# Graph attention over 8192 nodes: a 512-byte read of the adjacency at the head of ScalarE's DMA queue, and W asked for after the last adjacency block

## The diff under test

ScalarE's queue starts with a new transfer of 128 words (512 bytes) from row 0 of adjacency block 0 into a tile of its own, which nothing reads; piece 0 of x comes behind it on the same queue. The transfer of W leaves its place ahead of block 32 on SyncE's queue and comes after block 63. SyncE waits for the small read before the first store.

```diff
+        first_touch = sb("first_touch", [1, P], I32)
...
+        s_touch = sem("adjacency_touched")
...
-                if i == NB // 2:
-                    sp.dma_start(w_in[:, :], W).then_inc(s_w, 16)
                 if i == ADJ_SLOTS:
                     sp.wait_ge(s_wts, 1)
                 if i >= ADJ_SLOTS:
                     sp.wait_ge(s_mask, i - ADJ_SLOTS + 1)
                 sp.dma_start(adj[:, i % ADJ_SLOTS, :], adjT[i, :, :]).then_inc(s_adj[i % ADJ_SLOTS], 16)
+            sp.dma_start(w_in[:, :], W).then_inc(s_w, 16)
 
             rows = out.rearrange("(p t) d -> p t d", t=T)
+            sp.wait_ge(s_touch, 16)
             for n, (lo, hi) in enumerate(UNITS):
...
         def _(act):
 
+            act.dma_start(first_touch[:, :], adjT[0, 0:1, 0:P]).then_inc(s_touch, 16)
             act.dma_start(x_all[:, 0:X_PIECES[0][2], :], x[0, :, :, :]).then_inc(s_x[0], 16)
             nc.scalar.preload_act_table_set("natural_log_exp_and_others")
```

## The computation

```python
def gnn(h, adj, W, a):                       # h: 8192x128, adj: 8192x8192 int32
    Wh = h @ W
    a1, a2 = a[:128], a[128:]
    e = leaky_relu((Wh @ a2)[:, None] + (Wh @ a1)[None, :], negative_slope=0.2)
    scores = where(adj > 0, e, -1e9)
    return elu(softmax(scores, axis=1) @ Wh)
x = layernorm(x + gnn(x, adj, W, a), axis=-1)
```

## Baseline

| | before |
|---|---|
| time, median of 2 runs | 145.09 us (145.02 to 145.15) |
| profiled execution: time; span of the slowest core | 145.55 us; 143.7 us |
| spans of the 8 cores | 142.4 to 143.7 us, granted clock 0.976 to 0.986 |
| busy: PE, DVE, ACT, POOL | 130.1, 117.6, 106.6, 53.5 us |
| chain that ended last: DMA, DVE, PE, ACT | 49%, 17%, 13%, 12% |
| ScalarE's masks waiting for adjacency, 11 to 100 us | 15.4 us in 20 waits |
| VectorE's weights waiting for masks, 11 to 100 us | 10.3 us in 15 waits |
| W: issue; landing | at 49.9 us; 17.0 us later |
| first use of W by TensorE | weights at 128.4 us |
| last use of SyncE's queue for adjacency | an issue at 105.6 us |

### Profiler output for the unedited kernel

The page is one execution under the profiler, slowest core; times in us unless marked ns, Lnnn a source line. Parts: engine busy times, 40 slices in busy tenths (PEclk is TensorE's granted clock), DMA queues, the critical chain, the costliest instruction groups (busy, mean ns, idle before and its releaser), DMA issues.

```text
span 143.7 us, 3224 instructions; the slowest of 8 cores (142.4 to 143.7 us)
## 1 busy us (share of the span) xinstructions
PE 130.1 (91%) x1104; PEld 126.7 (88%) x1104; DVE 117.6 (82%) x276; ACT 106.6 (74%) x239; POOL 53.5 (37%) x45
## 2 busy tenths in 40 slices
PE   7888999999999999999999999999998999899410
PEld 7758999998999998999998999999998999799300
DVE  0679999799997777996789997969989689938782
ACT  3349796768899477789768899766999999113592
POOL 2000005100297933095943077943059993000000
PEclk9999999999999999999999999999999999999975
DMA  4999999999999999999999999999999994000022
GB/s 104 245 310 330 339 329 312 343 331 333 348 328 273 263 311 323 318 340 321 342 338 334 336 330 291 322 298 355 342 318 332 349 354 157 0 0 7 0 73 73
DMA packets 12545, 38.62 MB, mean 269 GB/s; under 512 B 1392, under 2 KB 2288, under 8 KB 12528
## 3 DMA queue, kind: packets, MB, share of 16 engines
q1 hardware_dynamic: 12384, 38.15, 82.4%
q10 hardware_dynamic: 144, 0.26, 0.5%
HBM read 37.88 MB, written 0.52 MB: 267 GB/s over the span
## 4 chain that ended last, share of the span: by engine, by line
DMA 49%; DVE 17%; PE 13%; ACT 12%; issue 7%; ACTq 0%; DVEq 0%
DMA adj<-adjT 49%; ACT mask L398 6%; DVE wts L553 5%; DVE wts L561 5%; PE acc_a L738 5%; PE acc_b L738 3%; ACT z_all L415 3%; PE acc_b L724 2%; DVE dot L529 2%; PE r_ps L763 1%; DVE stats L658 1%; ACT ln_var L473 1%; DVE x_all L651 1%; PE acc_a L807 1%; ACT x_all L481 1%
## 5 line engine op out<-in xcount | busy, mean ns | idle before, releaser
L398 ACT ACTIVATE mask<-adj 128x512 bf16<-128x512 int32 (+1 forms) x114 | 70.7, 665 | 16.6 <-DMA adj<-adjT 16.1
L553 DVE SCALAR_TENSOR_TENSOR wts<-r_ps,u,mask 128x512 f32<-128x512 f32 x104 | 72.0, 745 | 10.8 <-ACT mask L398 10.6
L738 PE MATMUL acc_b<-z_all,wts 128*128 128x129 f32 x608 | 71.0, 276 | 1.8 <-DVE wts L553 0.9
L738 PEld LDWEIGHTS acc_b<-z_all,wts 128*128 128x128 f32 x608 | 69.2, 192 | 2.7 <-issue 2.0
L738 PE MATMUL acc_a<-z_all,wts 128*128 128x129 f32 x416 | 48.3, 276 | 1.2 <-ACT z_all L415 0.5
L738 PEld LDWEIGHTS acc_a<-z_all,wts 128*128 128x128 f32 x416 | 47.2, 192 | 1.9 <-issue 0.9
L415 ACT ACTIVATE z_all<-x_all,z_all 128x128 f32<-128x128 f32 x64 | 24.2, 388 | 0.0
L305 POOL TENSOR_TENSOR x_acc<-x_acc,x_all 128x512 f32<-128x512 f32 x14 | 17.9, 1278 | 15.4 <-DVE b_arg L547 14.6
L561 DVE SCALAR_TENSOR_TENSOR wts<-r_ps,u,mask 128x512 f32<-128x512 f32 x24 | 16.4, 745 | 2.3 <-ACT mask L398 1.8
L314 POOL TENSOR_TENSOR dot<-x_all,k_key 128x512 f32<-128x512 f32 x9 | 11.5, 1275 | 11.7 <-DVE sk L523 11.7
L324 POOL TENSOR_TENSOR z_all<-z_all,f 128x1032 f32<-128x1032 f32 x5 | 9.5, 1907 | 13.1 <-DVE b_arg L547 13.0
(11 more groups left out here) (71 smaller groups left out, 65.0 us busy)
## 6 DMA issues: line engine op xcount, KB each, us to landing
adj<-adjT SPq DMA_DIRECT2D x64, 512.0 KB, 17.8
x_all<-x SPq DMA_DIRECT2D x15, 256.0 KB, 17.6
out<-x_all SPq DMA_DIRECT2D x3, 128.0 KB, 1.9
x_all<-x ACTq DMA_DIRECT2D x1, 256.0 KB, 3.5
out<-x_all SPq DMA_DIRECT2D x2, 64.0 KB, 2.0
wa_t<-WTa SPq DMA_DIRECT2D x1, 65.0 KB, 3.2
w_in<-W SPq DMA_DIRECT2D x1, 64.0 KB, 17.0
```

Source lines behind the costliest of these rows:

```text
L398: return nc.scalar.activation(mask[:, i % MASK_SLOTS, lo:hi], adj[:, i % ADJ_SLOTS, lo:hi], ACT.Relu, scale=OPEN)
L553: return nc.vector.scalar_tensor_tensor(out=wts[:, i % W_SLOTS, lo:hi], in0=r[:, lo:hi], scalar=u[:, i:i + 1], in1=mask[:, i % MASK_SLOTS, ...
L738: return nc.tensor.matmul(acc(c, t), lhs, z_all[:, j, :], start=j == START[c] and place(c, t)[2] == 0, stop=j == END[c] - 1, skip_group_ch ...
```

## Forecast, written ahead of the run

The adjacency stream bounds the kernel from 12 to about 103 us, then ScalarE to 122 us. Gains of 0.6 and 0.2 us give 144.3 us at best; with the hole credited a little over half, 144.6 us, range 143.8 to 145.5.

## Timing with the edit

Run time went up by 1.5%.

| | before | changed |
|---|---|---|
| time, median | 145.12 us (10 runs) | 147.42 us (11 runs) |
| ratio, 95% interval | 1 | 1.0151 (1.0125 to 1.0176) |
| profiled execution: time; span of the slowest core | 145.55; 143.7 us | 149.6; 147.7 us |
| spans of the 8 cores | 142.4 to 143.7 us | 142.0 to 147.7 us |

The kernel became slower by 1.5%, some 2.2 us; the range of the prediction ended at 145.5 us.

The account below looks back on a forecast made before the run.

Parts of the forecast that it names:

- hole of 0.6 us: Between x and the first adjacency, engines almost empty for two 0.3 us slices; an early small read saves up to 0.6 us.
- 0.2 us for W: Mid-stream: moving W behind block 63 frees 64 KB, 0.2 us at 340 GB/s; W still lands well before use at 128 us.
- 0.96 us of slack: At the head: piece 0 lands at 4.24 us, is wanted at 5.20 us; one more issue of about 0.4 us fits.
- The rival that was named: At the head: piece 0 queues behind slow first adjacency access, lands 0.4 + 0.6 us or more later; time 145.5 us.
- Whatever makes the whole stream earlier should reach the end: Adjacency stream bounds 12 to about 103 us, then ScalarE to 122 us; an earlier stream gains nearly in full.

Follow-up runs that it names:

- run 220: Not a follow-up run: the 220 products TensorE ran in the kernel before, against 226 from 60 to 85 us in the changed kernel.

## Looking back

### Why the prediction was wrong

**What was predicted.** 144.6 us, from two gains (a hole of 0.6 us at the head of the adjacency stream, 0.2 us for W) and a cost of nothing, because piece 0 of x, issued 0.4 us later, was to land 0.4 us later, within 0.96 us of slack. Measured: 147.42 us, slower by 1.5% (1.3 to 1.8%).

**The main cause.** The 512-byte read holds ScalarE's queue for about 0.5 us, so piece 0 of x is issued at 1.27 us instead of 0.74 us, just behind piece 1 on SyncE's queue, and lands 5.7 to 10 us into the run instead of 3.6 to 5.5 us. TensorE waits for it, and on some cores runs at half its clock after the wait. That the late issue makes the loss is shown without the read: with ScalarE only waiting, so that piece 0 went out at 1.31 us, the kernel took 147.54 us, ratio 1.0163 (1.0132 to 1.0194), the loss of the change. With the same read behind piece 0 it took 144.98 us. Whether the place behind piece 1 or the later moment does it is not told apart, as no run moved piece 1.

**The step that failed: "so 0.4 us fits into 0.96 us of slack".** The step was that piece 0, issued later by one short issue (0.4 us forecast, 0.50 to 0.53 us measured), lands later by as much. It took the time from issue to landing, 3.5 us, as a constant, and from one core: before, it was 2.9 to 4.8 us, which left 0.4 to 1.6 us until the first score (the first use of x), core by core. In the changed kernel it was 4.5 to 8.7 us. Before, on core 2, piece 0 shared the engines with `wa_t` (the 65 KB for the key vector, on SyncE's queue) from about 1.8 us on and had 0.24 of its 0.26 MB by 3.5 us. After, SyncE's queue had the engines nearly to itself at first (144 packets up to 2.5 us on core 2, against the 2 of the small read): `wa_t` landed 1.8 to 2.6 us after its issue instead of 2.7 to 4.4 us, and piece 1 came next. On the worst core 16 packets of that queue then took 1.73 us each, while ScalarE's queue moved nothing. The Trainium skill's page "DMA: Bandwidth & Descriptors", section "Queues, rings and completion order", says that the queues of SyncE and ScalarE lie on the same 16 engines, each of which takes turns between the queues that have work; the traces agree, in the packets of both queues that ran side by side before (83 and 61 between 2.5 and 3.5 us).

**The rival that was named had the right victim and the wrong reason and size.** It let piece 0 queue behind a slow first access to the adjacency, for 145.5 us. Whose bytes are read does not matter: 512 bytes of the tensor with W transposed and a, in the same place, gave 147.7 us, of x 147.64 us.

**What was not in the sum at all: TensorE's clock.** While it waits for x, TensorE has nothing to do after its two idle products (multiplications whose result nobody reads), on the slowest core from 6.1 to 10.1 us. On some cores it came back at half its clock: granted 0.50, that is 1.2 GHz, from 11 to 15 us on the slowest core; a transpose took 421 ns instead of 272 ns and the query products 3.62 instead of 1.88 us. Two cores with the first score at 7.3 us show its worth: the one at full clock began its products at 13.1 us and ended with a span of 143.2 us, the other began at 15.2 us and needed 145.0 us. The Trainium skill's page "TensorE: Matmul & The Clock Gate", Part 1, says that the array runs at 1.2 or 2.4 GHz by how busy it has lately been; the slowest core agrees, with a granted 0.50 after it stood still from 6.1 to 10.1 us.

With the 512 bytes taken from x, two cores began their query products within 0.01 us of each other; these took 1.88 and 3.62 us, and the spans were 143.1 and 144.9 us. Over the 24 cores of the three kernels that lost as much (512 bytes of x, 512 bytes of W's tensor, no read but piece 0 issued at 1.31 us), the nine whose query products took 1.88 us had spans of 142.3 to 143.9 us, the fifteen others 143.9 to 145.9 us. With 9 idle products instead of 2, x about as late, the kernel took 146.49 us, ratio 1.0072 (1.0037 to 1.0108), where the change had 1.0151: half of the loss came back. The other half stayed with the query products at 1.88 to 1.96 us on every core: the four cores with first scores at 7.7 to 8.1 us still had spans of 143.6 to 144.8 us.

**The hole of 0.6 us did not close.** With the small read behind piece 0, where x is not disturbed, the DMA rate still falls to 27 GB/s for 0.3 us before the adjacency flows, as it does without the read (14 GB/s), and both kernels have the same ratio, 0.9968. Whether it belongs to the adjacency at all is not shown.

**W costs nothing, as forecast.** A gain of 0.2 us was forecast; W's move alone gave a ratio of 0.9968 (0.9936 to 1.0000), up to 0.9 us and perhaps nothing.

**Where the late start went.** "Whatever makes the whole stream earlier should reach the end" held the other way round only in part. On the slowest core the first product came 6.9 us later than on the slowest core before, the end of the span 4.0 us later: adjacency had piled up in its slots, so that the masks waited 0.5 us for it in all instead of 16.1 us, and TensorE ran 226 products from 60 to 85 us where it had run 220.

**Still open:** what holds the x packets from about 2.4 to 4.2 us, 16 of them at 1.73 us each on the slowest core. The small read alone is not it: without one, with piece 0 issued at 1.31 us, 16 packets took 1.7 us each. The adjacency blocks alone are not it: with the first held back until x was in, 15 packets took 1.6 us each. No run was without both, so a first access to the adjacency by either is not ruled out. Nor are they tied to SyncE's queue: with both pieces issued at the same moment they were ScalarE's on one core (8 packets, 1.5 us each).

### What to carry to other kernels

At the head of this kernel 0.5 us in the issue of a transfer on the path cost 1.5%: such a transfer is issued first, and nothing is put ahead of it on its queue, however small, for here whose 512 bytes were read made no difference and their place did. A slack of 1 us in front of TensorE isn't to be spent on the assumption that a transfer issued 0.5 us later lands 0.5 us later, and it is read on every core, not on one. Where TensorE has to wait for a first load, a few idle products more across the wait can keep its clock up; seven more gave half of the loss back here, but they hold the next work up where the load is in time, and the kernel before was not tried with them.

### What the runs showed that was not expected

- With W moved and no small read, issuing piece 0 at 0.74, 1.17 and 1.31 us gave ratios of 0.9968, 1.0063 and 1.0163: the last 0.14 us, which put it behind piece 1, cost about as much as the first 0.43 us.
- 512 bytes held ScalarE's queue for 0.51 us, longer than the 256 KB of piece 0 (0.37 us): an issue's time did not go by its bytes.
- Some 16 packets of x, as many as there are engines, took 1.6 to 1.7 us each at about 2.5 us into the run.
